# The maximum's scores ahead of the exponentials' scores in each slot of TensorE

## What was changed

In each even slot the call that issues the maximum's scores, with the wait for its operands in slot 0, is put in front of the call that issues the exponentials' scores. Both calls, their waits and the programs of the other engines stay as they are.

```diff
                 for slot in range(UNITS):
                     if slot % 2 == 0:
-                        if on("C"):
-                            exp_pair(slot, c, kc)
                         if on("B"):
                             if slot == 0:
                                 pe.wait_ge(stacks_loaded, b * (16 * STACK_DMAS) + 16 * STACK_DMAS)
                             max_pair(slot, b, kb)
+                        if on("C"):
+                            exp_pair(slot, c, kc)
```

## The computation

```python
def cross_attn(xcat):                  # called for (origin, emap) and (origin, lbp)
    xn = layernorm(xcat) * ln_g + ln_b
    x1, x2 = jnp.split(xn, 2, axis=0)
    q = x1 @ Wq.T + bq ; k = x2 @ Wk.T + bk ; v = x2 @ Wv.T + bv     # 8 heads of 8
    dots = jnp.einsum('bhid,bhjd->bhij', q, k) * scale
    attn = jax.nn.softmax(dots, axis=-1)
    out = jnp.einsum('bhij,bhjd->bhid', attn, v)
    return out.transpose(0, 2, 1, 3).reshape(b_, n_, dim) @ Wo.T + bo
h = cross_attn(origin, emap) + cross_attn(origin, lbp)
h = h + attn(_layernorm(h))
h = h + expert_ffn(_layernorm(h))
```

## Baseline

| | |
|---|---|
| measured time, median of 3 | 1427.03 us |
| the profiled execution's own time | 1426.53 us |
| its span in the trace | 1424.7 us |
| TensorE matmul (PE) busy | 1369.3 us, 96% |
| VectorE (DVE) busy | 1069.9 us, 75% |
| ScalarE (ACT) busy | 976.1 us, 69% |
| GpSimd (POOL) busy | 760.0 us, 53% |
| mean granted TensorE clock | 0.987 |

### Its profile

How to read it: one execution, slowest core, us unless ns; L and a number is a source line. 1 busy time by engine, 2 the same in 40 slices (tenths; PEclk the granted TensorE clock), 3 DMA queues, 4 the chain that set the end, 5 groups by cost and what they waited for, 6 DMA issues and landing times.

```text
span 1424.7 us, 42213 instructions
## 1 busy us (share of the span) xinstructions
PE 1369.3 (96%) x14349; PEld 954.5 (67%) x14349; DVE 1069.9 (75%) x2394; ACT 976.1 (69%) x1796; POOL 760.0 (53%) x1796
## 2 busy tenths in 40 slices
PE   4999999999999999999999999999999999999996
PEld 2457667677677766767767676776776776677664
DVE  3677877877777787887787787788778778778742
ACT  1467676777777777777777777777777777777662
POOL 2455555555555555555555555555555555555331
PEclk9899999999999999999999999999999999999996
DMA  2222222222212212222221221221222222122100
GB/s 64 63 63 64 47 57 64 52 48 64 60 43 61 64 45 57 64 49 51 64 58 43 63 63 46 57 64 46 54 64 55 46 63 63 44 60 58 33 7 6
DMA packets 108042, 76.07 MB, mean 53 GB/s; under 512 B 56389, under 2 KB 107846, under 8 KB 108010
## 3 DMA queue, kind: packets, MB, share of 16 engines
q1 hardware_dynamic: 108010, 75.65, 22.7%
HBM read 51.52 MB, written 24.06 MB: 53 GB/s over the span
## 4 chain that ended last, share of the span: by engine, by line
PE 91%; issue 3%; DMA 2%; SPq 1%; DVE 1%; ACT 1%; POOL 1%; POOLq 0%; DVEq 0%; ACTq 0%
PE o_bank L415 17%; PE exp_bank L399 12%; PE m L641 9%; PE max_bank L384 8%; PE m L454 5%; PE m L587 4%; PE m L519 4%; PE m L424 4%; PE m L566 4%; PE m L509 4%; PE m L426 3%; PE m L554 3%; PE m L464 2%; PE m L494 2%; PE m L634 2%
## 5 line engine op out<-in xcount | busy, mean ns | idle before, releaser
L819 DVE TENSOR_REDUCE neg_max<-max_bank 125x4 f32<-125x1000 f32 x512 | 612.0, 1195 | 53.9 <-PE max_bank L384 43.1
L666 ACT ACTIVATE probs<-exp_bank 125x1000 f32<-125x1000 f32 x512 | 513.0, 1002 | 143.0 <-PE exp_bank L399 142.7
L415 PE MATMUL o_bank<-probs,v_aug 125*32 125x250 f32 x4096 | 273.4, 380 | 0.0
L399 PE MATMUL exp_bank<-q_stack,k_stack 51*125 51x250 bf16 (+1 forms) x2048 | 219.4, 293 | 6.4 <-issue 4.1
L384 PE MATMUL max_bank<-k_stack,q_stack 48*125 48x250 bf16 x2048 | 198.3, 271 | 5.9 <-DMA k_stack<-k_parts 4.2
L1011 POOL TENSOR_TENSOR st<-st,minus_half 125x2 f32<-125x2 f32 (+1 forms) x192 | 175.6, 915 | 15.1
L399 PEld LDWEIGHTS exp_bank<-q_stack,k_stack 51*125 51x125 bf16 (+1 forms) x2048 | 97.6, 131 | 102.5 <-issue 78.5
L415 PEld LDWEIGHTS o_bank<-probs,v_aug 125*32 125x32 f32 x4096 | 118.8, 110 | 66.3 <-issue 32.5
L1043 POOL TENSOR_TENSOR z_parts<-z_rest,z_parts 128x500 bf16<-128x500 f32 x64 | 68.4, 1068 | 168.8 <-DVE z_parts L853 168.8
L1025 POOL TENSOR_TENSOR sh_parts<-neg_max,one 125x16 bf16<-125x16 f32 x128 | 27.6, 216 | 227.7 <-DVE neg_max L819 225.7
L641 PE MATMUL m<-x_rows,w_sb 128*128 128x250 f32 x512 | 145.7, 408 | 1.5 <-ACT x_rows L730 0.8
(11 more groups left out here) (113 smaller groups left out, 2455.1 us busy)
## 6 DMA issues: line engine op xcount, KB each, us to landing
x_in<-x SPq DMA_DIRECT2D x64, 187.5 KB
k_parts<-z_parts SPq DMA_DIRECT2D x128, 93.8 KB, 3.0
k_stack<-k_parts SPq DMA_DIRECT2D x128, 93.8 KB
k_stack<-k_parts SPq DMA_DIRECT2D x128, 62.5 KB
q_parts<-z_parts SPq DMA_DIRECT2D x64, 93.8 KB, 2.4
q_stack<-q_parts SPq DMA_DIRECT2D x128, 46.9 KB
q_stack<-shift_parts SPq DMA_DIRECT2D x256, 5.9 KB
q_stack<-q_parts SPq DMA_DIRECT2D x128, 31.2 KB
```

The costliest lines, as they stand in the source:

```text
L399: last = pe.matmul(exp_bank[0:P, m, kt * NT:(kt + 1) * NT], k_stack[k][at:at + rows, side, pair, kt * P:(kt + 1) * P], q_stack[k][at:at + ...
L415: last = pe.matmul(o_bank[32 * j:32 * j + 32, side * NT:(side + 1) * NT], v_aug[k][:, side * R + kt, head, :], probs[:, head, kt, :], star ...
L666: act.activation(probs[:, head:head + 2].rearrange("p h k q -> p h (k q)"), exp_bank[0:P, :, 0:R * NT], ACT.Exp, scale=SCALE).then_inc(exp ...
L819: dve.tensor_reduce(neg_max[:, side].rearrange("p r (m g) -> p m r g", g=PAIRS)[:, :, :, pair], max_bank[0:P, :, 0:R * NT].rearrange("p m ...
```

## A guess before measuring

The prediction took TensorE to bound the kernel, busy for 1369.3 of 1424.7 us. Its one counted term, about 0.18 us in each of some 61 batches, is 11 us; it forecast 1437 us, range 1427 to 1445.

## Measured

Run time went up by 0.84%.

The changed kernel took 1440.12 us (median of 4 runs, 1438.60 to 1441.11), against 1427.15 us (4 runs, 1426.83 to 1429.37) of the kernel before: ratio 1.0084, 95% interval 1.0068 to 1.0100. It is slower: by 12.0 us by that ratio, by 13.0 us by the two medians.

A forecast was written before the change was run, and what follows sets the result against it.

The forecast's parts named there:

- TensorE bounds the kernel: Whole kernel: TensorE is busy for 1369.3 of 1424.7 us, so a longer wait at the front of a slot counts.
- slot 4 is the place: Front of slot 4: the maximum's weights wait for VectorE's reduction, 0.15 and 0.24 us in two batches, about 0.18 us each.
- the reduction of slot 2 would not move forward to meet the scores: VectorE's reduction before slot 4: its start hangs on earlier TensorE work of the same batch, so it starts no earlier.
- ScalarE has the slack: Every slot: ScalarE gets its scores about 0.3 us later but is idle often enough; nothing put down for it.
- the other slots have no such wait or nearly none: Fronts of the slots other than slot 4: no wait for VectorE's reduction, or one close to zero.
- The sum, 11 us: Whole kernel: about 0.18 us of wait in each of some 61 batches, 11 us of added time.

## Review

### Why the prediction was right

The main cause: with the maximum's scores in front, TensorE reaches slot 4 before VectorE has finished the reduction of slot 2, whose bank those scores overwrite, and nothing is left in front to cover the rest of that reduction. The growth ahead of slot 4 is 0.178 us of the 0.181 us by which an iteration grew, 10.1 of the 10.4 us over 57 iterations. With the order changed in slot 4 alone the kernel took 1438.95 us; with it changed in the seven other slots 1428.39 us; with it changed everywhere and two small operations of VectorE moved out of the reductions' way 1428.80 us; with the first of these, a cast, put back ahead of slot 2's reduction and nothing else different, 1439.11 us. The kernel before took 1427 to 1429 us beside them.

Point by point:

- That TensorE bounds the kernel, so that a longer wait at the front of a slot counts: right for slot 4, whose wait was paid in full. It was 96% busy before and after. What changed was the chain that ended last, with VectorE from 1% to 17%.
- That slot 4 is the place, at 0.15 and 0.24 us in two iterations and 0.18 us on the average: right, in place and in size. The measured growth from slot 2 to slot 4 is 0.178 us. The two iterations alone average 0.20 us, and the prediction doesn't say where its 0.18 comes from; the trace of the kernel before gives it, as over 55 iterations the exponentials' weights went in 0.12 us ahead of the reduction's end, and the maximum's could have gone in 0.05 us behind it. (The first of the two waits is reckoned to 718.34, where the row of those weights says 718.35; it changes nothing.)
- That the reduction of slot 2 would not move forward to meet the scores: right. It starts 1.69 us (mean) after the start of ScalarE's copy into `z_parts` in both kernels, as a subtraction and a cast of VectorE that hang on that copy stand ahead of it.
- That ScalarE has the slack: right. Its idle time ahead of the exponentials, waiting for their scores, grew from 142.7 to 194.8 us, and seven slots in which they came later cost nothing (ratio 0.9993). The scores came later by 0.2 us in six of the eight slots, taken by the start of the exponential after the front of the slot, where the prediction says 0.3 us in every slot.
- That the other slots have no such wait or nearly none: not quite. In 16 of 55 iterations slot 8 waited for the reduction of slot 6, after a small product of VectorE ahead of it, the row mask's, had taken 0.83 us and not 0.15. There the interval from slot 6 to slot 8 grew by 0.28 us, and 0.21 us of it came back in the next one, out of a wait of TensorE for ScalarE's cast of the turned maxima that is there in every iteration (in the changed kernel the idle ahead of the weight loads that follow this cast is 0.28 us where slot 8 didn't wait and 0.07 us where it did). On the average it leaves 0.02 us per iteration.
- The sum, 11 us, against 10.4 us in mid-run and 12 to 13 us in the whole. Added to the 1427 us of the kernel before it gives 1438 us, where the prediction says 1437; that is 3 us short of the measured 1440.12 us. The profiled execution of the change spent more of its last stretch at the lower clock level, 2.2 us more for the same matmuls, and the runs of one kernel spread by more than that.

### What to carry to other kernels

Of two groups of matmuls at the front of a slot, put first the one whose bank was released longest ago: it hides the wait of the other, and a busy figure of 96% doesn't show whether it does. To price a swap, look in the trace, slot by slot, at the time from the end of the operation that frees the bank to the first weight load in the slot; where it is below the usual delay of a release (0.05 us here), the difference is the wait that a swap brings in each iteration, and where it is above, there is none. Then ask what TensorE waits for next: slot 4's 0.18 us was paid in full, while of slot 8's 0.28 us a later wait for ScalarE gave back 0.21. When a relieved wait brings no time, compare the intervals between fixed points before the theory is dropped: the relief may have been spent at the next place on the same chain.

### What the runs showed of the hardware

VectorE's product for the row mask, on 250 numbers, took 0.15 us with no GpSimd operation beside it. When it started inside one of GpSimd's large additions or subtractions it took 0.66 to 0.85 us, and it ended within 0.02 us of that one. In the changed kernel with the cast moved behind slot 2's reduction it started at 768.98 inside GpSimd's subtraction (768.64, 1.07 us) and ended at 769.72, GpSimd's at 769.71. The Trainium skill, "SBUF — State Buffer", section "SBUF: two separate sides", states that VectorE and GpSimd share one pair of ports and that "The shared pair is an exclusive lock, not a bandwidth split", which VectorE needs for an operation with two SBUF inputs while GpSimd's reads SBUF. For these operations the trace agrees: the row mask's product has two such inputs and was held, while the copy from PSUM ahead of it (L903) kept its 0.28 us inside the same GpSimd operation and the reductions kept their 1.19 to 1.20 us.

It doesn't hold for every GpSimd operation. In the two runs of the changed kernel with this product moved to slot 9, it started 0.43 to 0.56 us into GpSimd's power of a few columns (1.33 us, two inputs from SBUF as well), and it took 0.15 us in all 59 such meetings of each trace. One of them:

```profile
746.14 1.33 POOL L1012 TENSOR_TENSOR st<-st,minus_half 125x6 f32<-125x6 f32 x1
```

```profile
746.59 0.15 DVE L931 TENSOR_TENSOR row_mask<-nonzero 125x2 f32<-125x2 f32 x1
```

By the rule of the page it would have been held to the end of the power; here the measurement decides. Why the power doesn't hold it is left open.

When both start nearly together, either can win. In the kernel before, two iterations show this (timeline; the addition is L999):

```profile
760.60 0.86 POOL L999 TENSOR_TENSOR xc<-x_in,st 125x384 f32<-125x384 f32 x1
760.62 0.15 DVE L905 TENSOR_TENSOR row_mask<-nonzero 125x2 f32<-125x2 f32 x1
...
781.49 0.83 POOL L999 TENSOR_TENSOR xc<-x_in,st 125x384 f32<-125x384 f32 x1
781.51 0.83 DVE L905 TENSOR_TENSOR row_mask<-nonzero 125x2 f32<-125x2 f32 x1
```

Both times VectorE's starts 0.02 us behind. Once it took 0.15 us and GpSimd's 0.86, and once 0.83 us and GpSimd's 0.83. Of the 58 meetings with this addition in that trace, the product stayed short in all 29 in which it started ahead or up to 0.014 us behind, was held in all 5 with 0.018 us or more, and went either way in the 24 between. So a kernel whose engines are in step can take one course or the other with no change to its program; this may be why, of the kernel with the order changed in seven slots, the slowest run lay 7 us above the fastest (in its trace the product was long in 24 of 55 iterations), but only one execution of it was profiled, so that is left open.
